# A vision tower on one core: score sums from three bf16 parts, a fourth gather buffer, sums of squares two heads at a time

## The diff under test

The shifted half scores of the dense head (128x128 fp32) are split on VectorE into three bf16 parts by two copies and two subtractions; TensorE transposes the three parts with bf16 matmuls (one fp32 transpose before). ScalarE copies parts and counts out of PSUM in one 512-column bf16 copy (two copies of 128 columns before). The pick matrix becomes bf16; a step's two fp32 matmuls become six bf16 ones that accumulate in groups of three, beside the same two for the counts. The 8 KB a partition that the smaller pick matrix frees become a fourth buffer: 15 of the 21 heads of a trip rotate over four buffers, the last six over three. For the sums of squares, ScalarE puts the two heads of a step on 64 partitions each with two activations of 198 columns, and TensorE sums both heads with one matmul against a two-column block of ones.

```diff
-SLOTS = 3
+SLOTS = 4
+SLOT = ((0, 1, 2, 3) * 3 + (0, 1, 2) * 3)
+BACK = ((3,) * 3 + (4,) * 12 + (3,) * 6)
...
-        ones = sb("ones", [D, 1])
+        ones = sb("ones", [2 * D, 2])
...
-        pick = sb("c_pick", [2 * NK, CHUNKS * TILE])
-        pick_b = pick[:].bitcast(BF16).rearrange("p (k two) -> p k two", two=2)[:, :, 1]
+        pick = sb("c_pick", [2 * NK, CHUNKS * TILE], BF16)
...
+        rest = sb("shifted_rest", [TILE, 2 * NK])
+        thirds = sb("shifted_thirds", [TILE, 3, 2 * NK], BF16)
+        sr = sb("sr", [2 * NK, 4 * TILE], BF16)
...
-                            for hh in (2 * n, 2 * n + 1):
-                                for t in range(2):
-                                    mm = nc.tensor.matmul(ps[0][0:TT, QSS + t * HQ + hh:QSS + t * HQ + hh + 1], qsq[:, hh % (HQ // 2), tok(t)], ones[:], start=True, stop=True)
+                            for t in range(2):
+                                mm = nc.tensor.matmul(ps[0][0:TT, QSS + t * HQ + 2 * n:QSS + t * HQ + 2 * n + 2], qsq[:, n, tok(t)], ones[:], start=True, stop=True)
...
-                    for h in range(ND):
-                        mm = nc.tensor.transpose(ps_d[1][:, h * TILE:(h + 1) * TILE], shifted_sim[:, h].rearrange("p a k -> p (a k)"), k["ident"][:])
+                    for j in range(3):
+                        mm = nc.tensor.matmul(ps_d[1][:, j * TILE:(j + 1) * TILE], thirds[:, j, :], ident_b[:], start=True, stop=True)
...
                             for a in range(2):
-                                mm = nc.tensor.matmul(bank[:, a * TILE:(a + 1) * TILE], pick[:, (at + a) * TILE:(at + a + 1) * TILE], sT[:, h * TILE:(h + 1) * TILE], start=True, stop=True)
-                            for a in range(2):
-                                mm = nc.tensor.matmul(bank[:, (2 + a) * TILE:(3 + a) * TILE], pick_b[:, (at + a) * TILE:(at + a + 1) * TILE], rT[:, h * TILE:(h + 1) * TILE], start=True, stop=True)
+                                chunk = pick[:, (at + a) * TILE:(at + a + 1) * TILE]
+                                for j in range(3):
+                                    nc.tensor.matmul(bank[:, a * TILE:(a + 1) * TILE], chunk, sr[:, (2 - j) * TILE:(3 - j) * TILE], start=(j == 0), stop=(j == 2))
+                                mm = nc.tensor.matmul(bank[:, (2 + a) * TILE:(3 + a) * TILE], chunk, sr[:, 3 * TILE:4 * TILE], start=True, stop=True)
...
-                            nc.scalar.activation(qsq[:, 2 * n % (HQ // 2):2 * n % (HQ // 2) + 2, :].rearrange("p a t -> p (a t)"), ps[2 + n % 2][0:D, 0:2 * NP], ACT.Square).then_inc(S["q_sq"], 1)
+                            nc.scalar.activation(qsq[0:D, n, :], ps[2 + n % 2][0:D, 0:NP], ACT.Square)
+                            nc.scalar.activation(qsq[D:2 * D, n, :], ps[2 + n % 2][D:2 * D, NP:2 * NP], ACT.Square).then_inc(S["q_sq"], 1)
...
-                    nc.scalar.activation(sT[:], ps_d[1][:, 0:ND * TILE], ACT.Copy).then_inc(sT_ready, 1)
-                    nc.scalar.activation(rT[:], ps_d[1][:, ND * TILE:2 * ND * TILE], ACT.Copy).then_inc(rT_ready, 1)
+                    nc.scalar.activation(sr[:], ps_d[1][:], ACT.Copy).then_inc(rT_ready, 1)
...
-                    rows = G[(b * NG + g) % SLOTS]
+                    rows = G[SLOT[b * NG + g]]
...
-                    wait_apart(pool, scaled, t * NG + g + 1, met)
+                    wait_apart(pool, scaled, t * NG + g + 1 + SLOTS - BACK[b * NG + g], met)
...
-                    top.then_inc(stage_ready, 1)
+                        own.step(top)
+                    own.wait()
+                    whole = shifted_sim[:].rearrange("p h a k -> p (h a k)")
+                    own.link(nc.vector.tensor_copy(thirds[:, 0, :], whole))
+                    own.link(nc.vector.tensor_tensor(rest[:], whole, thirds[:, 0, :], ALU.subtract))
+                    own.link(nc.vector.tensor_copy(thirds[:, 1, :], rest[:]))
+                    nc.vector.tensor_tensor(thirds[:, 2, :], rest[:], thirds[:, 1, :], ALU.subtract).then_inc(stage_ready, 1)
```

More of the change, by code:

```diff
@@ L77 @@
 A_ACT_STEPS = 14
-FRONT_STEPS = 256
+FRONT_STEPS = 260
 FRONT_REST = 2
@@ L238, in tower @@
         qsq_OT = sb("qsq_OT", [128, 4 * W])
-        qsq = qsq_OT[0:D, :].rearrange("p (h t) -> p h t", h=HQ // 2)
+        qsq = qsq_OT[:].rearrange("p (n t) -> p n t", n=HQ // 2)
         OT = qsq_OT[:].rearrange("p (n w) -> p n w", n=4)
@@ L305, in tower @@
         kv_sum = sb("kv_sum", [TILE, 2, HV, D])
-        pick = sb("c_pick", [2 * NK, CHUNKS * TILE])
-        pick_b = pick[:].bitcast(BF16).rearrange("p (k two) -> p k two", two=2)[:, :, 1]
+        pick = sb("c_pick", [2 * NK, CHUNKS * TILE], BF16)
         shifted_sim = sb("shifted_sim", [TILE, ND, 2, NK])
-        sT = sb("sT", [2 * NK, ND * TILE])
-        rT = sb("rT", [2 * NK, ND * TILE], BF16)
+        rest = sb("shifted_rest", [TILE, 2 * NK])
+        thirds = sb("shifted_thirds", [TILE, 3, 2 * NK], BF16)
+        sr = sb("sr", [2 * NK, 4 * TILE], BF16)
         E = [sb(f"E{e}", [TILE, 2 * TILE]) for e in range(3)]
@@ L362, in tower @@
         landed = [sem(f"landed{hh}") for hh in range(ND, HV)]
-        stage_ready, rank_ready, sT_ps, rT_ps, sT_ready, rT_ready = (
-            sem("d_" + s) for s in ("stage_ready", "rank_ready", "sT_ps", "rT_ps", "sT_ready", "rT_ready"))
+        stage_ready, rank_ready, sT_ps, rT_ps, rT_ready = (
+            sem("d_" + s) for s in ("stage_ready", "rank_ready", "sT_ps", "rT_ps", "rT_ready"))
         m_ps, e_ready, w_ready, fin, a_out = (sem("d_" + s) for s in ("m_ps", "e_ready", "w_ready", "fin", "a_out"))
@@ L370, in tower @@
         bstep = sem("b_vector_step")
-        SETUP = 15
+        SETUP = 18
         consts_in, setup = sem("a_consts_in"), sem("a_setup")
@@ L730, in dense @@
                     wait_apart(pe, stage_ready, t + 1, met)
-                    for h in range(ND):
-                        mm = nc.tensor.transpose(ps_d[1][:, h * TILE:(h + 1) * TILE], shifted_sim[:, h].rearrange("p a k -> p (a k)"), k["ident"][:])
+                    for j in range(3):
+                        mm = nc.tensor.matmul(ps_d[1][:, j * TILE:(j + 1) * TILE], thirds[:, j, :], ident_b[:], start=True, stop=True)
                     mm.then_inc(sT_ps, 1)
                     wait_apart(pe, rank_ready, t + 1, met)
[L735 to L738, removed]
+                    for r in range(TOPK):
+                        mm = nc.tensor.matmul(ps_d[1][:, 3 * TILE:4 * TILE], rank_of[:, :, :, r].rearrange("p a k -> p (a k)"), ident_b[:], start=(r == 0), stop=(r == TOPK - 1))
                     mm.then_inc(rT_ps, 1)
@@ L759, in dense @@
                             if n == 0:
-                                wait_apart(pe, sT_ready, t + 1, met)
                                 wait_apart(pe, rT_ready, t + 2, met)
@@ L1100, in head @@
                         pool.wait_ge(rows_ready, t + 2)
-                    wait_apart(pool, scaled, t * NG + g + 1, met)
+                    wait_apart(pool, scaled, t * NG + g + 1 + SLOTS - BACK[b * NG + g], met)
                     for j in range(TOPK):
-                        pool.indirect_dma_start(G[(b * NG + g) % SLOTS][:, j * 128:(j + 1) * 128], None, c["table"],
+                        pool.indirect_dma_start(G[SLOT[b * NG + g]][:, j * 128:(j + 1) * 128], None, c["table"],
                                                 bass.IndirectOffsetOnAxis(ap=rows_at[b][:, g * TOPK + j:g * TOPK + j + 1], axis=0)).then_inc(landed[g], 16)
@@ L1122, in _ @@
                 dve.wait_ge(consts_in, CONSTS)
-                nc.vector.memset(ones[:], 1.0).then_inc(setup, 1)
+                for a in range(2):
+                    for c2 in range(2):
+                        nc.vector.memset(ones[a * D:(a + 1) * D, c2:c2 + 1], float(a == c2)).then_inc(setup, 1)
                 for t in range(2):
@@ L1363, in front @@
                         top = nc.vector.tensor_tensor(shifted_sim[:, :, p, :], sim[:, p * HV:p * HV + ND, :], val[p][:, 0:ND, 0:1].to_broadcast([TILE, ND, NK]), ALU.subtract)
-                        if p == 0:
-                            own.step(top)
-                    top.then_inc(stage_ready, 1)
+                        own.step(top)
[5 more added lines that the diff above has]
+                    nc.vector.tensor_tensor(thirds[:, 2, :], rest[:], thirds[:, 1, :], ALU.subtract).then_inc(stage_ready, 1)
                     yield
```

## The computation

```python
q = _rmsnorm(_rope(q), q_norm_w)                  # q * rsqrt(mean(q*q) + eps) * w, 16 heads of 64
...
def _pk(x, Wq_pk, pk_keys):                       # 8 heads, 64 keys, P = 2 halves
    sim = jnp.einsum('pbnhd,pkhd->pbnhk', q, pk_keys)
    scores, idx = jax.lax.top_k(sim, 16)
    score = scores[0][..., :, None] + scores[1][..., None, :]
    final_scores, pk_idx = jax.lax.top_k(score.reshape(..., 256), 16)
    return softmax(final_scores), index[pk_idx]   # rows of a table of 4096 rows a head
k = einsum('bnhk,bnhkd->bnhd', kv_scores, keys_table[ind])
v = einsum('bnhk,bnhkd->bnhd', kv_scores, values_table[ind])
```

## The kernel as it stood

| what | value |
|---|---|
| time, median of 3 runs | 15038.83 us (15028.8 to 15049.7) |
| profiled execution's own time; its span | 14994.58 us; 14992.6 us |
| busy: PE, PEld, DVE, ACT, POOL | 78%, 66%, 65%, 54%, 71% |
| mean granted TensorE clock | 0.635 of full speed |
| GpSimd's idle time before gathers, by releaser | issue 3308.0 us, scaled rows 487.3 us (longest 91.6), row numbers 419.1 us (longest 219.6) |
| ScalarE's idle time before scaling, until gathered rows landed | 394.9 us |
| squares on ScalarE (64x396), 512 of them | 253.9 us, 496 ns each |
| subtraction on VectorE (128x64) ahead of the dense head, 198 of them | 42.8 us, 221 ns each |

### One profiled run, no edit

The page is one execution under the profiler, slowest core; times in us unless marked ns, Lnnn a source line. Parts: engine busy times, 40 slices in busy tenths (PEclk is TensorE's granted clock), DMA queues, the critical chain, the costliest instruction groups (busy, mean ns, idle before and its releaser), DMA issues.

```text
span 14992.6 us, 258243 instructions
## 1 busy us (share of the span) xinstructions
PE 11727.3 (78%) x63618; PEld 9951.4 (66%) x63618; DVE 9777.2 (65%) x56119; ACT 8048.7 (54%) x24870; POOL 10610.1 (71%) x11093
## 2 busy tenths in 40 slices
PE   6777878788888888788888877888888888888544
PEld 5666666667667667666766766666676666676433
DVE  4766666666666666666666666676666666666652
ACT  2555555555555555555555555555555555555432
POOL 1777777777777777777777777777777777777774
PEclk6666666666666656666666666666666666666555
DMA  1222222222222222222222222222222222222221
GB/s 36 76 74 80 80 73 78 79 74 77 78 78 72 79 75 76 79 77 72 79 78 72 81 79 79 73 77 78 74 78 77 74 80 77 73 78 78 78 74 48
DMA packets 599400, 1122.75 MB, mean 75 GB/s; under 512 B 279137, under 2 KB 284595, under 8 KB 597654
## 3 DMA queue, kind: packets, MB, share of 16 engines
q0 software_dynamic: 354816, 727.37, 18.8%
q1 hardware_dynamic: 242966, 377.42, 8.0%
HBM read 1042.37 MB, written 63.72 MB: 74 GB/s over the span
## 4 chain that ended last, share of the span: by engine, by line
PE 37%; DVE 26%; ACT 17%; issue 11%; POOL 8%; DMA 0%; SPq 0%; ACTq 0%; DVEq 0%; POOLq 0%
ACT GW L1024 8%; POOL G L1104 8%; DVE kv_sum L1469 4%; DVE sims L1412 3%; PE ps L552 3%; PE ps_a L753 3%; PE ps L544 3%; PE ps L655 3%; DVE ranks L1350 2%; PE ps_d L765 2%; PE ps L646 2%; ACT P_hid L916 2%; PE ps_d L724 2%; PE ps L599 2%; PE ps L626 2%
## 5 line engine op out<-in xcount | busy, mean ns | idle before, releaser
L1104 POOL DMA_INDIRECT G<-in_table,rows_at x11088 | 10609.8, 957 | 4214.4 <-issue 3308.0
L1024 ACT ACTIVATE GW<-G,weight 128x128 f32<-128x128 f32 x11088 | 3647.9, 491 | 573.7 <-DMA G<-in_table,rows_at 394.9
L1412 DVE SCALAR_TENSOR_TENSOR sims<-iota,placef,pairs 128x50 f32<-128x50 f32 x11088 | 2223.3, 266 | 2.0
L1452 DVE SCALAR_TENSOR_TENSOR E<-ps_d,E 128x256 f32<-128x256 f32 x1584 | 666.2, 421 | 2190.5 <-ACT E L1004 2176.7
L753 PE MATMUL ps_a<-T,E 128*128 128x128 f32 x6336 | 1619.9, 402 | 233.6 <-DVE E L1452 229.6
L1469 DVE TENSOR_REDUCE kv_sum<-GW 128x128 f32<-128x2048 f32 x693 | 1577.0, 2276 | 334.4 <-ACT GW L1024 334.4
L753 PEld LDWEIGHTS ps_a<-T,E 128*128 128x128 f32 x6336 | 1306.3, 287 | 480.7 <-issue 470.8
L765 PE MATMUL ps_d<-sT,c_pick 128*128 128x128 f32 x6336 | 1486.1, 381 | 15.5 <-ACT sims L987 15.5
L765 PEld LDWEIGHTS ps_d<-sT,c_pick 128*128 128x128 f32 x6336 | 1325.2, 290 | 62.6 <-issue 62.6
L916 ACT ACTIVATE P_hid<-ps,nb,rq 99x99 f32<-99x99 f32 (+1 forms) x2048 | 948.3, 476 | 711.1 <-DVE nb L1215 702.4
L599 PE MATMUL ps<-v,PT 99*99 99x64 f32 x6144 | 830.8, 292 | 230.3 <-DVE O L1224 228.6
(11 more groups left out here) (219 smaller groups left out, 22657.1 us busy)
## 6 DMA issues: line engine op xcount, KB each, us to landing
T<-dense_rows SPq DMA_DIRECT2D x792, 256.0 KB
G<-in_table,rows_at POOLq DMA_INDIRECT x11088
kv_rows<-kv_sum SPq DMA_DIRECT2D x99, 512.0 KB
r_kv<-kv_rows SPq DMA_DIRECT2D x64, 792.0 KB
pix<-in_pixT SPq DMA_DIRECT2D x66, 594.0 KB, 4.4
xb<-xn_rows SPq DMA_DIRECT2D x99, 32.0 KB
r_h<-h_rows SPq DMA_DIRECT2D x64, 49.5 KB
r_x<-xn_rows SPq DMA_DIRECT2D x64, 49.5 KB
```

The costliest lines, as they stand in the source:

```text
L1024: ins = nc.scalar.activation(scaled_rows[:, :, j], rows[:, j * 2 * D:(j + 1) * 2 * D], ACT.Copy, scale=weight[b][:, g, j:j + 1])
L1104: pool.indirect_dma_start(G[(b * NG + g) % SLOTS][:, j * 128:(j + 1) * 128], None, c["table"], bass.IndirectOffsetOnAxis(ap=rows_at[b][:, ...
L1412: own.step(nc.vector.scalar_tensor_tensor(out=onehot[:, hh % HG, kk, :], in0=iota[:], scalar=placef[:, hh, kk:kk + 1], in1=pairs[:, 1, ND ...
```

## A guess before measuring

No single engine was taken as the bound, but a chain across engines, mostly TensorE (37%). About 320 us saved, less 60 (VectorE) and 30 (ScalarE), plus 60 (fourth buffer): 290 us gained, 14,750 us, range 14,560 to 14,950.

## On the chip

The kernel now needs 0.67% less time.

The kernel takes 14938.84 us (median of 6 runs, 14904.88 to 14964.97) against 15038.74 us before (6 runs): a ratio of 0.9933, 95% interval 0.9915 to 0.9951. It became 100 us faster, where 290 us were forecast.

The account below looks back on a forecast made before the run.

Parts of the forecast that it names:

- A dense step's matmuls shrink from 1.06 to 0.86 us: TensorE, dense steps: eight bf16 matmuls replace two fp32 and two bf16, saving 0.2 us a step, 320 us over 1584 steps.
- half of TensorE's saved time becomes saved time: TensorE's 5550 us on the chain is 0.47 of its busy time, so 680 us saved there gives about 320.
- The clock as the way to slower: Granted clock falls from 0.635 as TensorE has less to do; at 0.57 about 15,080 us; chance of slower 0.08.
- The forecast's own price: At clock 0.57, TensorE's 5550 us on the chain grows by some 600 us, half that if dense work is already lower.
- The squares, forecast at half of TensorE's saving less 30 us for ScalarE's second operation: Sums of squares: matmuls halve, 360 us of 719.5, counted at about half; ScalarE's second square adds 100 us, some 30 counting.
- 60 us for VectorE's split: Four dependent 128x128 VectorE operations in each of 99 tiles, 1.2 us a tile, 120 us, half of it on the chain.
- 60 us for the fourth buffer: Shorter waits of GpSimd for scaled rows (487 us) and ScalarE for landed rows (395 us), partly on the chain: 60 us gained.
- GpSimd as the floor at 14500 us: GpSimd's gathers and their issue, 13918 us, with waits about 14500, limit what is left as TensorE gets faster.

## Looking back

### Why the prediction was wrong in size

The direction was right, and the time of 14938.84 us lies inside the stated range, close to its slow end, though two terms of the sum behind it failed; the gain was 100 us instead of 290. Point by point:

- *A dense step's matmuls shrink from 1.06 to 0.86 us.* Right: 0.85 us by the start times at the lower clock, and 310 us over the whole trace where 320 were forecast; the squares saved 294 where 360 were. The step that failed is the next one, that half of TensorE's saved time becomes saved time, because that held the granted clock fixed. **The main cause: with less to do in the dense steps TensorE is granted its upper clock level for less of the time, and its other work becomes slower by about as much as the dense steps became faster.** The mean granted clock fell from 0.635 to 0.615 in the profiled executions, and all matmuls but the picks and the squares, counted from each start to the next, took 9741 us instead of 9452. With two overwritten matmuls added to each dense step, which restores the old load, the clock was 0.634 and the kernel took 14879.65 us, 59 us less than the changed kernel; with four added, 0.652 and 14873.48 us. TensorE's busy time was 11411, 11422 and 11425 us in the three, since the other matmuls went back to 9492 and 9281 us, by about what was added. That the kernel even gains 59 us at the same busy time is measured, but why is not shown. The score parts, forecast to save 150 us on the chain, brought nothing beside the squares: the kernel with score parts and squares but three buffers took 14918.78 us, the one with the squares alone 14912.23 us. Without the squares, score parts and fourth buffer together brought 47 us (15033.07 to 14985.96).
- *The clock as the way to slower.* The mechanism was named, but as an unlikely extreme (0.57 and a slower kernel), instead of a term of the sum. Runs of one kernel give a rough price: six runs of the changed kernel went from 14964.97 us at a clock of 0.614 to 14904.88 at 0.620, some 10 us for each 0.001, while a line through 17 runs of the kernel before gives about 5, and through the 11 runs with the squares undone about 6. By these, the way from 0.634 (the median of those 17) to 0.617 (the median of the changed kernel) is an estimated 85 to 170 us of the 190 that are missing. The forecast's own price, 600 us or half of that for 0.065, would have given 80 to 160. The Trainium skill (TensorE: Matmul & The Clock Gate, "Part 1: The HAM clock gate") says that the throttled state is the default and "activity releases the throttle". The doses of added matmuls agree, 0.615, 0.634 and 0.652; but not all activity does so here: a stretch of 56.6 us with TensorE busy for 45.8 of them stayed at 0.50 throughout.
- *The squares, forecast at half of TensorE's saving less 30 us for ScalarE's second operation.* Right in size when they stand alone. ScalarE's squares took 86 us more (340.1 against 253.9) where 100 were estimated. Alone the squares took the kernel to 14912.23 us, 121 us less than before, where 360 us at 0.47 less 30 gives 139. Together with the rest they are worth 47 us (14985.96 us without them).
- *60 us for VectorE's split.* Its four operations take 1.1 us a tile, near the 1.2 estimated, but what they cost the kernel stays open: the kernel with the split and two added matmuls a step (14879.65 us) was 33 us below the squares alone, at a clock 0.004 higher and with overlapping spreads. The run with the split cut to one copy was slower (15001.47 us at a clock of 0.605), which the clock confounds.
- *60 us for the fourth buffer.* Wrong: with three buffers for all heads and the rest of the change kept, the kernel took 14918.78 us, no slower than with four. The fourth buffer cut GpSimd's wait for scaled rows from 464.3 to 293.7 us and lengthened its wait for row numbers from 359.2 to 555.7; the gathers then waited for VectorE, which makes those numbers.
- *GpSimd as the floor at 14500 us.* Not tested: no run came near it.

What stays open is why squares and score parts are worth less beside each other, why the added matmuls bring a gain and not only a draw, and what lowered the clock further when two parts were zero.

### What to carry to other kernels

Where a profile shows a mean granted clock between its two levels, TensorE's time is no sum of durations: price a cut in its work at both levels, look at what fills TensorE just before the clock rises, and allow for a cut there being paid back elsewhere. A few overwritten matmuls in such a place cost one small run and tell whether the clock or the work sets the pace. A further buffer helps only as far as the next wait of its engine; add that wait up before counting the first one as gained.

### What the runs showed of the hardware

Adding 3168 and then 6336 bf16 matmuls of 128 columns left TensorE's busy time within 14 us of 11411 us and raised the mean granted clock from 0.615 to 0.634 and 0.652; the kernel became faster by 59 and 65 us. Identical trips of one execution came in two lengths for the same stretch, 56.1 us at a clock of 0.50 and 51.2 us at 0.60. All matmuls but the picks and the squares took 9452, 9741, 9492 and 9281 us, from start to start, at mean clocks of 0.635 (before), 0.615 (changed), 0.634 and 0.652 (with the added matmuls). The kernel with two of the three score parts zero, the same matmuls and three VectorE operations a tile fewer had the lowest clock of all, 0.605; which of the two did it was not separated.
